# Second attention: key and query tiles turned into the stacks by transposing DMA transfers instead of TensorE transposes and VectorE copies

## The edit

The tiles are turned by `dma_start_transpose` from SyncE, one DMA per tile out of `natural` straight into the stack. TensorE's transposes, their two PSUM bank uses and VectorE's copies are gone. The copy into `k_high` or `q_high` is an event of its own (ck0 to cq1) with a later place in the list, and waits for the transposing DMA. Some semaphores of other stages are merged to make room for two new ones.

```diff
-    "r00 norm2 s00 L00 s01 P1 w0 tk0 norm3 hi2 k0 w1 n L01 hi3 low2 m s10 s11 dk0 tk1 r01 k1 a r10 r11 low3 dk1",
-    "norm4 s00 tk2 r00 hi4 w0 m P1 r01 s01 L00 a w1 tk3 norm5 hi5 L01 n k2 s10 s11 r10 tq0 r11 low4 tq1 dk2 low5",
-    "P1 L00 s00 k3 w0 s01 dk3 o q0 m do L01 s10 r00 w1 dq0 n r01 s11 r10 q1 v0 r11 dq1 dv0 root a",
+    "r00 tk0 tk1 norm2 s00 L00 s01 P1 w0 norm3 hi2 k0 w1 n L01 hi3 low2 m ck0 s10 s11 dk0 r01 k1 a ck1 tk2 r10 r11 low3 dk1",
+    "norm4 s00 r00 tk3 hi4 w0 m P1 r01 ck2 s01 L00 a w1 norm5 hi5 L01 n k2 s10 s11 ck3 r10 tq0 r11 low4 tq1 cq0 dk2 low5",
+    "P1 L00 s00 cq1 k3 w0 s01 dk3 o q0 m do L01 s10 r00 w1 dq0 n r01 s11 r10 q1 v0 r11 dq1 dv0 root a",
...
-MISC = ("k", "q", "v", "tk", "tq", "o", "m", "a")
+MISC = ("k", "q", "v", "o", "m", "a")
...
+        turned = [sem(f"turned{j}") for j in range(2)]
...
+        def turned_at(u, j):
+
+            return 16 * (3 * u + j // 2 + 1)
...
-            def copy_high(event, use, par):
-
-                sp.wait_ge(misc_taken[use[0]], use[1] + 1)
+            def turn(event, u, par):
+
                 name, t, _ = event
+                j = t + (KT if name == "tq" else 0)
+                stack = (k_stack if name == "tk" else q_stack)[par]
+                sp.wait_ge(low_done, 6 * u + j + 1)
+                sp.dma_start_transpose(stack[:, :, P * t:P * t + P],
+                                       natural[:, j].rearrange("p h d -> p (h d)")).then_inc(turned[j % 2], 16)
+
+            def copy_high(event, u, par):
+
+                name, t, _ = event
+                j = t + (KT if name == "cq" else 0)
+                sp.wait_ge(turned[j % 2], turned_at(u, j))
                 cols = slice(P * t, P * t + P)
-                if name == "tk":
+                if name == "ck":
                     dma = sp.dma_start(k_high[par][0:D1, :, cols], k_stack[par][0:D1, :, cols])
...
-            def turn(event, use, u):
-                name, t, _ = event
-                j = t + (KT if name == "tq" else 0)
-                bank, ready = emptied(use)
-                pe.wait_ge(low_done, 6 * u + j + 1)
-                for h in range(HU):
-                    mm = pe.transpose(bank[:].bitcast(F16)[:, P * h:P * h + P], natural[:, j, h, :], ident16[:])
-                mm.then_inc(ready, 1)
...
-            def high(u, par, j, start=None):
-
-                if j == 0 and start is not None:
-
-                    for bank in range(MBANKS):
-                        act.wait_ge(misc_taken[bank], start[bank])
+            def high(u, par, j):
+
+                if not (isinstance(u, int) and u == 0):
+                    act.wait_ge(turned[j % 2], turned_at(u - 1, j))
                 act.wait_ge(normed, normed_at(u, j))
...
-            def take_turned(event, use, par):
-
-                name, t, _ = event
-                bank, taken = filled(use)
-                stack = k_stack[par] if name == "tk" else q_stack[par]
-                dve.tensor_copy(stack[:, :, P * t:P * t + P].bitcast(F32), bank[:].rearrange("p (h t) -> p h t", h=HU)).then_inc(taken, 1)
```

More of the change, by code:

```diff
@@ L722, in experts_layer0 @@
         w_in = [sem(f"w_in{i}") for i in range(2)]
-        gate_in, bias_in, spread_in = sem("gate_in"), sem("bias_in"), sem("spread_in")
+        small_in = sem("small_in")
         var_done, root_done = sem("var_done"), sem("root_done")
@@ L743, in _ @@
         def _(sp):
-            sp.dma_start(gate[:], io["gate0"]).then_inc(gate_in, 16)
-            sp.dma_start(bias[:], io["bias0"].partition_broadcast(P)).then_inc(bias_in, 16)
-            sp.dma_start(spread[:], io["spread0"]).then_inc(spread_in, 16)
+            sp.dma_start(gate[:], io["gate0"]).then_inc(small_in, 16)
+            sp.dma_start(bias[:], io["bias0"].partition_broadcast(P)).then_inc(small_in, 16)
+            sp.dma_start(spread[:], io["spread0"]).then_inc(small_in, 16)
             def load(k, par):
@@ L760, in _ @@
             sp.dma_start(k_gain[:], io["k_gain"].partition_broadcast(P)).then_inc(layer1_in, 16)
-            sp.dma_start(keep["bout"][:], io["bout"].partition_broadcast(P)).then_inc(keep["bout_in"], 16)
-            sp.dma_start(keep["wout"][:], io["wout"]).then_inc(keep["wout_in"], 16)
+            sp.dma_start(keep["bout"][:], io["bout"].partition_broadcast(P)).then_inc(keep["late_in"], 16)
+            sp.dma_start(keep["wout"][:], io["wout"]).then_inc(keep["late_in"], 16)
             with sp.Fori(0, PAIRS // 2 - 1) as j:
@@ L925, in _ @@
                 mm.then_inc(parts_turned, 1)
-            pe.wait_ge(spread_in, 16)
+            pe.wait_ge(small_in, 48)
             pe.wait_ge(ctx_taken, 8)
@@ L1117, in _ @@
             centre(3)
-            dve.wait_ge(gate_in, 16)
+            dve.wait_ge(small_in, 48)
             dve.tensor_copy(gate_hi[:], gate[:]).then_inc(gate_split, 1)
@@ L1142, in hiddens @@
                         dve.scalar_tensor_tensor(hidden[c % 2][:], up_ps[:], HIDDEN_SCALE, gated[c % 2][:], ALU.mult, ALU.mult).then_inc(hidden_done, 1)
-            dve.wait_ge(bias_in, 16)
             hiddens(0, routed=False)
@@ L1241 @@
 PLACES = KT // WIDE
-TURNED_BY = "V"
 ATTENDED_BY = "A"
@@ L1282, in plan_step @@
                 of = 2
-            elif name in ("tk", "tq", "v", "dv", "norm", "hi", "low"):
+            elif name in ("tk", "tq", "ck", "cq", "v", "dv", "norm", "hi", "low"):
                 of = 1
@@ L1290, in plan_step @@
     return out
-MISC = ("k", "q", "v", "tk", "tq", "o", "m", "a")
+MISC = ("k", "q", "v", "o", "m", "a")
 PARTS = ("k", "q", "v", "o")
 def unit_start():
-    out, turns = [], [("tk", t, 0) for t in range(KT)] + [("tq", t, 0) for t in range(QT)]
+    out, turns = [], [("t" + name, t, 0) for name, t in KQ]
+    copies = [("c" + name, t, 0) for name, t in KQ]
     for name, t in KQ:
@@ L1310, in unit_start @@
             out.append(turns[j - 2])
+        if j > 2:
+            out.append(copies[j - 3])
     one = [(name, t, 1) for name, t in KQ]
-    out += [turns[4], ("low", 5, 0), one[0], turns[5], ("d", one[0])]
+    out += [turns[4], copies[3], ("low", 5, 0), one[0], turns[5], copies[4], copies[5], ("d", one[0])]
     for job in one[1:4]:
@@ L1499, in _ @@
                 if event[0] in ("tk", "tq"):
-                    copy_high(event, use, 0)
+                    turn(event, 0, 0)
+                elif event[0] in ("ck", "cq"):
+                    copy_high(event, 0, 0)
                 elif event[0] == "m":
@@ L1514, in batch @@
                         if event[0] in ("tk", "tq"):
-                            copy_high(event, use, 1 - hf)
+                            turn(event, UB * b + hf + 1, 1 - hf)
+                        elif event[0] in ("ck", "cq"):
+                            copy_high(event, UB * b + hf + 1, 1 - hf)
                         elif event[0] == "m":
@@ L1525, in _ @@
                 nc.gpsimd.memset(k_high[par][:].bitcast(F32), 0.0).then_inc(cleared, 1)
-            pool.wait_ge(keep["bout_in"], 16)
+            pool.wait_ge(keep["late_in"], 32)
             for g in range(4):
@@ L1660, in project @@
                 mm.then_inc(ready, 1)
-            pe.wait_ge(keep["wout_in"], 16)
+            pe.wait_ge(keep["late_in"], 32)
             for event, use in START_EVENTS:
@@ L1667, in _ @@
                     shared(event, use, 0, event[2])
-                elif name in ("tk", "tq"):
-                    turn(event, use, 0)
                 elif name == "r":
@@ L1690, in batch @@
                             shared(event, use, b + u // UB, u % UB)
-                        elif name in ("tk", "tq"):
-                            turn(event, use, UB * b + hf + event[2])
                         elif name == "m":
@@ L1781, in take_values @@
                 act.copy(v_cols[par][:, event[1], :, 0:D1], heads(bank)).then_inc(v_high, 1)
-            def take_turned(event, use, par):
-                name, t, _ = event
-                bank, taken = filled(use)
-                stack = k_stack[par] if name == "tk" else q_stack[par]
-                act.copy(stack[:, :, P * t:P * t + P].bitcast(F32), bank[:].rearrange("p (h t) -> p h t", h=HU)).then_inc(taken, 1)
             def take_max(use, buf):
@@ L1806, in _ @@
                 elif name == "hi":
-                    high(event[2], event[2], event[1], use[1:] * MBANKS if event[2] else None)
-                elif name in ("tk", "tq") and TURNED_BY == "A":
-                    take_turned(event, use, 0)
+                    high(event[2], event[2], event[1])
                 elif name == "m":
@@ L1814, in batch @@
                 b = bt.b
-                for s, events, start in bt.steps():
+                for s, events, _ in bt.steps():
                     hf, p = s // PU, s % PU
@@ L1824, in batch @@
                         elif name == "hi":
-                            high(UB * b + hf + event[2], (hf + event[2]) % UB, event[1], start)
-                        elif name in ("tk", "tq") and TURNED_BY == "A":
```

(7 more changed lines are left out.)

## What the kernel has to compute

```python
q = (ln @ Wq).reshape(b, m, h, d).transpose(0, 2, 1, 3)
kv = jnp.concatenate([xn @ Wkv, ln @ Wkv], axis=1)
kv = kv.reshape(b, n + m, 2, h, d)
k = kv[:, :, 0].transpose(0, 2, 1, 3)
v = kv[:, :, 1].transpose(0, 2, 1, 3)
qn = rmsnorm(q, qn_g) * scale
kn = rmsnorm(k, kn_g)
sim = jnp.einsum('bhid,bhjd->bhij', qn, kn)
sim = jnp.where(padded_mask[:, None, None, :], sim, max_neg)
attn = jax.nn.softmax(sim, axis=-1)
out = jnp.einsum('bhij,bhjd->bhid', attn, v)
out = out.transpose(0, 2, 1, 3).reshape(b, m, h * d)
return out @ Wout + bout
```

## Where the time went without the edit

| what | value |
|---|---|
| time, three runs | 1159.32, 1160.57, 1162.16 us (median 1160.57) |
| span of the profiled execution | 1163.8 us |
| busy over the span | PE 83%, DVE 74%, ACT 68%, POOL 55% |
| DMA engines' share of the span, hardware queue | 15.3% |
| `e_k_high<-e_k_stack`, 64 DMAs of 128 KB, issue to landing | 2.6 us |
| `e_q_high<-e_q_stack`, 32 DMAs of 128 KB, issue to landing | 2.6 us |

### Profiler output for the unedited kernel

How to read it: one execution, slowest core, us unless ns; L and a number is a source line. 1 busy time by engine, 2 the same in 40 slices (tenths; PEclk the granted TensorE clock), 3 DMA queues, 4 the chain that set the end, 5 groups by cost and what they waited for, 6 DMA issues and landing times. The chain is left out here.

```text
span 1163.8 us, 26435 instructions
## 1 busy us (share of the span) xinstructions
PE 962.2 (83%) x9571; PEld 617.0 (53%) x9571; DVE 855.8 (74%) x2003; ACT 793.1 (68%) x1567; POOL 641.2 (55%) x572
## 2 busy tenths in 40 slices
PE   2699899557999965699988988998898888769885
PEld 1366666423444432266666666666666667644374
DVE  7778787457666677588888898888889887567731
ACT  2277887777545453599899898989989897743031
POOL 4145444432778843376678675667866566302425
PEclk9899999866999986799999999999999999969898
DMA  7411110040000001011111011111101111060150
GB/s 266 74 15 17 24 20 0 4 153 8 21 21 26 14 1 24 10 25 29 29 29 29 15 24 21 29 29 29 30 15 25 19 30 29 2 249 1 48 145 23
DMA packets 76241, 46.55 MB, mean 40 GB/s; under 512 B 55160, under 2 KB 73063, under 8 KB 75310
## 3 DMA queue, kind: packets, MB, share of 16 engines
q1 hardware_dynamic: 74696, 42.32, 15.3%
q0 software_dynamic: 1440, 2.82, 0.7%
HBM read 26.44 MB, written 8.77 MB: 30 GB/s over the span
## 5 line engine op out<-in xcount | busy, mean ns | idle before, releaser
L1551 POOL TENSOR_TENSOR e_p_lo<-e_probs,e_p_hi 128x1024 f16<-128x1024 f32 x64 | 136.4, 2132 | 119.8 <-ACT e_probs L1844 119.8
L1910 DVE TENSOR_REDUCE e_neg_max<-e_row_scores 128x1 f32<-128x512 f32 x256 | 167.2, 681 | 7.2 <-PE e_row_scores L1623 6.0
L1842 ACT ACTIVATE e_p_hi<-e_scores 128x512 f16<-128x512 f32 x256 | 152.6, 596 | 10.2 <-PE e_scores L1727 7.2
L1534 POOL TENSOR_TENSOR e_raw<-e_raw,e_inv 128x512 f32<-128x512 f32 x90 | 93.3, 1044 | 74.1 <-DVE e_inv L1882 74.1
L404 POOL TENSOR_TENSOR b_p_lo<-b_probs,b_p_hi 128x512 f16<-128x512 f32 x64 | 74.0, 1156 | 96.8 <-ACT b_probs L555 95.8
L1639 PE MATMUL e_mix<-e_v_cols,e_p_hi 128*128 128x65 f16 x1024 | 108.1, 193 | 21.1 <-POOL e_p_lo L1551 20.5
L1726 PE MATMUL e_scores<-e_q_stack,e_k_stack 128*128 128x256 f16 x512 | 124.1, 274 | 0.2 <-DMA e_q_high<-e_neg_rows 0.2
L1727 PE MATMUL e_scores<-e_q_high,e_k_high 128*128 128x256 f16 x512 | 123.7, 273 | 0.0
L1639 PEld LDWEIGHTS e_mix<-e_v_cols,e_p_hi 128*128 128x128 f16 x1024 | 95.1, 96 | 34.6 <-POOL e_p_lo L1551 31.4
L1623 PE MATMUL e_row_scores<-e_k_high,e_q_high 65*128 65x512 f16 x256 | 97.8, 389 | 17.3 <-DVE e_neg_max L1910 14.8
L797 POOL TENSOR_TENSOR c_h_lo<-c_hidden,c_h_hi 128x512 f16<-128x512 f32 x68 | 78.7, 1157 | 55.8 <-ACT c_h_hi L1003 54.7
(11 more groups left out here) (399 smaller groups left out, 2905.4 us busy)
## 6 DMA issues: line engine op xcount, KB each, us to landing
e_k_high<-e_k_stack SPq DMA_DIRECT2D x64, 128.0 KB, 2.6
e_q_high<-e_q_stack SPq DMA_DIRECT2D x32, 128.0 KB, 2.6
w<-in_w SPq DMA_DIRECT2D x2, 2048.0 KB, 10.3
c_w<-in_w SPq DMA_DIRECT2D x17, 192.0 KB, 2.4
placed_scratch<-in_no_rows SPq DMA_DIRECT2D x1, 2313.0 KB, 18.8
a_mask_q<-in_mask_q SPq DMA_DIRECT2D x4, 512.0 KB, 7.9
a_mask_k<-in_mask_k SPq DMA_DIRECT2D x1, 2048.0 KB, 14.4
parts_scratch<-a_parts SPq DMA_DIRECT2D x8, 256.0 KB, 2.4
```

Of the source, the lines that this page charges most:

```text
L1534: nc.gpsimd.tensor_tensor(raw[par][:, j], raw[par][:, j], bc(inv[:, HU * j:HU * j + HU], (P, HU, D1), 2), ALU.mult).then_inc(normed, 1)
L1551: nc.gpsimd.tensor_tensor(p_lo[buf][i][:], probs[i][:], p_hi[buf][i][:], ALU.subtract).then_inc(lo_done[i], 1)
L1842: act.activation(p_hi[p % 2][i][:, at, :], scores[n % SBANKS][:], ACT.Exp).then_inc(exp_done, 1)
L1910: dve.tensor_reduce(neg_max[buf][:, 2 * i + qt:2 * i + qt + 1], row_scores[qt % RBANKS][:], AX.X, ALU.max, negate=True).then_inc(max_done, 1)
```

## Timing with the edit

Change in run time: +2.8%.

With the change the kernel takes 1192.72 us (1189.51 to 1197.09) against 1160.05 us before; the ratio is 1.0281, with a 95% interval of 1.0256 to 1.0305. It is 2.8% slower, where 1141 us was predicted. The span of the profiled execution rose from 1163.8 to 1190.4 us.

What follows compares the result with a forecast made beforehand. It took TensorE, ScalarE and VectorE to bound the second attention together, with ScalarE the limit after the change. 25 us gained less 5 us for stage start and delayed maxima made 20 us faster, about 1141 us, range 1115 to 1215.

Steps and rivals of the forecast that it cites:

- The gain from lighter engines: Second attention: transposes and copies taken off TensorE and VectorE shorten ScalarE's waits, about 1.6 us per unit, 25 us over 16.
- The slack: Last low halves to r00 (first row score) of the third step: 7.65 us, minus 2.6 us copy, leaves 5.0 us.
- the bounds of 2.6 and 5.2 us: Assumed time of one 256 KB transposing DMA: 2.6 us (latency alone) to 5.2 us (twice the bytes); low end fits.
- The 5 us taken off for the start of the stage and for delayed row maxima: Second attention: 5 us lost at the stage's start, where nothing hides latency, and to delayed maxima.
- The other side: Serial transposing DMAs, 5.2 us or more each, delay r00 4.2 us in 16 units: 67 us, about 1202 us; slower 0.37.

## Looking back

### Why the prediction was wrong

**The main cause.** The second attention runs on a circle of dependences, not on the busy time of TensorE or VectorE. GpSimd normalises and splits the six tiles of a unit, with two splits of softmax weights in between, in 19.6 us without a pause; the last query tile is turned and its high half copied by DMA; the first row score of that unit, which needs this copy, runs on TensorE; and behind it, in the order of the list, come the sums that give GpSimd the next inverse root. Eight of the 16 units have such a row score and no output projection ahead of it. There it already came just as the copy landed (TensorE's waits for it were 0 to 0.6 us), 4.2 to 4.8 us behind the last low half. Turned by DMA, it comes 6.4 us behind it on average, and the period of those units grew from 32.5 to 36.5 us. Adding one 2.6 us DMA to this path in the kernel before, with no work taken away, cost as much: 1194.2 us, against 1192.7 us with the change and 1160 to 1161 us without either. Putting back TensorE and VectorE for the two query tiles alone brought 1162.3 us.

**The gain from lighter engines: wrong.** The prediction held that TensorE, VectorE and ScalarE set the pace together, that ScalarE would be the limit afterwards, and that its 16.0 us of waits for TensorE's projections (in 400 us) would shrink, 25 us in all. With the four key tiles turned by DMA and the queries as before, TensorE had 22 and VectorE 27 us less to do in 400 us, and the time was 1.0009 of that before (0.9990 to 1.0028). Those 16.0 us stayed 16.0 us, and ScalarE waited longer for GpSimd. With all six tiles turned by DMA they did shrink, to 7.4 us, and the kernel was slower all the same. So that wait did not set the period, and the 25 us counted from it were not there. The three engines were each 86 to 90% busy, but each follows the circle, and work taken off them helps only where it lies on it. GpSimd, the least busy at 279 of 400 us, has the longest part of it.

**The slack: the right step, read in the wrong unit.** The prediction asked whether the turn fits between the last low half and the first row score, and found 7.65 us, 5.0 us of them free for the turn. That unit has the output projection, 3.74 us of matmuls ahead of the row score. The next unit in the same trace has none, and there it is 4.22 us, or 1.6 us for the turn beside the 2.6 us copy. At the price that was assumed as the low bound, 2.6 us, the turn does not fit. It landed in 3.2 us (median), between the bounds of 2.6 and 5.2 us.

**The 5 us taken off for the start of the stage and for delayed row maxima: small either way.** GpSimd's first circle began 1.0 us later, and TensorE waited 0.2 us in 400 us for a row maximum on its way into `q_high`.

**The other side: the mechanism right, the sizes off.** The prediction named a late first row score as the strongest way to a slower kernel, 4.2 us in each of 16 units, 67 us against 25 us gained, 1202 us. It was late by 1.95 us on average, in half of the units, which lost 3.9 us each on average with the fallen clock included, and there was no 25 us to set against it. That 1202 us lies near the measured 1192.7 us is chance. In the units with a projection, the row score came earlier than before, 6.5 in place of 7.6 us behind the last low half, since TensorE no longer has to wait for the last query tile and turn it. That gave back 1.2 us per unit.

**What the prediction did not have: the clock.** In the units without a projection, TensorE stands idle ahead of the late row score, and during that wait or just behind it the granted clock falls: 0.59 over 4 us in one such unit, with matmuls at 0.42 in place of 0.27 us. The rest of the circle grows with it from 8.5 to 10.5 us, as much as the latency itself (2.0 beside 1.95 us). It did not fall without the wait: with four of six turns taken off TensorE and no wait there, the clock stayed at 1.00. The lighter TensorE has a share in it: with TensorE's load put back by transposes of a constant, the clock held in three of seven such units, behind waits of 1.7 us. In that run the rest of the circle took 8.24 us where the clock held and 9.91 us where it fell behind nearly the same wait, so that the fallen clock costs about 1.7 us per unit there. The wait and most of the loss stayed (1185.5 us). What the clock alone would give back of the whole time was not isolated.

**What cost nothing: the load of the transposing DMAs.** SyncE spends about 1.3 us on issuing each of them, and the DMA engines' share rose from 0.14 to 0.42. With four such DMAs per unit and a share of 0.35, the time was that of before.

The Trainium skill, "DMA: Bandwidth & Descriptors", section "Latency and other measured facts", gives 261 GB/s as the effective bandwidth of a transposing DMA whose middle dimension is not contiguous. From that figure, the 256 KB of a tile take 1.0 us, an estimate. The trace does not bear this out as the price of a turn: it has 3.2 us from issue to landing for a query tile and 3.6 us for a key tile, and on this path it is the landing that counts.

### What to carry to other kernels

When several engines are each near 90% busy and wait for each other in turn, take one period, follow the data around it, and add up the parts: if they close, the period is a circle of latencies, and work taken off an engine is worth only what shortens a part of it. Read slack in every kind of period that the kernel has, not in the one that the window happened to show, and take the smallest. A transfer by DMA in place of on-chip work belongs where the result is wanted late, as for the keys here (where it cost nothing and, with no work taken off the circle, gained nothing), not on the last link ahead of the next unit.

### What was not expected of the hardware

A turn of 128 x 1024 f16 by one DMA held SyncE for 1.23 to 1.42 us in 77 of the 96 turns of the changed kernel and for 2.5 us at most, where a 128 KB copy held it for 0.6 to 0.7 us, and two turns of one unit went out one behind the other (2.63 us for both). The landing varied: the median for the query tiles was 3.2 us in the changed kernel and 4.3 us in the one with TensorE kept busy. In the three kernels that turn the query tiles by DMA, 34 of 96 such turns took 3.9 to 5.1 us, and during each of them a packet of the profile's `instruction` queue was under way; during 56 of the 62 shorter ones none was. That this packet is what delays them is not shown. The clock was at 0.59 in a stretch of 4 us behind one of 4 us in which TensorE was busy for 1.22 us, and at 1.00 again in the next.
